# Last stage of a decoder layer: order of the value-output products, their copies and the row weights in the first steps, and the engine of one late subtraction

**Trace summary.** One profiled execution on the slowest core, in us unless ns is written; L12 is line 12 of the kernel. 1 busy time (PEld: TensorE's weight loads), 2 busy tenths in 40 slices (PEclk: granted clock), 3 DMA queues, 4 the chain that ended last, 5 costly groups with the idle time before them and its releaser, 6 DMA issues. The chain is left out here.

```text
span 1292.7 us, 20161 instructions
## 1 busy us (share of the span) xinstructions
PE 1249.5 (97%) x6852; PEld 637.4 (49%) x6852; DVE 780.1 (60%) x1860; ACT 594.0 (46%) x1440; POOL 538.8 (42%) x513
## 2 busy tenths in 40 slices
PE   5999999999999999999999999999998799999997
PEld 2455455445545544554554455455453355445553
DVE  6766357536635753563575366357566577776766
ACT  5643244315324431532443153244357566666664
POOL 1424324503422450343245034224302578878774
PEclk9999999999999999999999999999999899999999
DMA  9700112113011211301121130115030344454332
GB/s 328 261 2 2 33 49 83 33 37 83 13 33 50 82 33 38 74 21 33 50 82 33 41 90 1 33 49 161 19 132 0 90 123 119 113 134 122 94 82 66
DMA packets 128005, 94.56 MB, mean 73 GB/s; under 512 B 105888, under 2 KB 106656, under 8 KB 123936
## 3 DMA queue, kind: packets, MB, share of 16 engines
q1 hardware_dynamic: 127040, 93.18, 25.3%
q10 hardware_dynamic: 864, 0.08, 0.0%
HBM read 44.48 MB, written 24.12 MB: 53 GB/s over the span
## 5 line engine op out<-in xcount | busy, mean ns | idle before, releaser
L70 PE MATMUL bank<-xT,in_w 128*128 128x512 f16 x512 | 194.2, 379 | 4.3 <-DVE work L925 2.3
L72 PE MATMUL bank<-xT,in_w 128*128 128x512 f16 x512 | 194.0, 379 | 0.0
L71 PE MATMUL bank<-xT,in_w 128*128 128x512 f16 x512 | 194.0, 379 | 0.0
L203 POOL TENSOR_TENSOR xn<-xn 128x512 f16<-128x512 f32 x64 | 74.0, 1161 | 156.8 <-ACT xn L199 156.8
L1105 POOL TENSOR_TENSOR hsum<-hsum,hh 128x512 f32<-128x512 f32 x48 | 61.1, 1274 | 164.5 <-DVE hh L960 164.5
L830 ACT ACTIVATE work<-bank 128x512 f16<-128x512 f32 x64 | 37.3, 583 | 160.1 <-PE bank L72 160.1
L852 ACT ACTIVATE hT<-hh 128x512 f16<-128x512 f32 x64 | 40.3, 630 | 142.6 <-DVE hh L960 142.6
L964 DVE SCALAR_TENSOR_TENSOR hT<-hh,hT 128x512 f16<-128x512 f32 x64 | 73.8, 1154 | 44.5 <-ACT hT L852 44.5
L70 PE MATMUL bank<-hT,conv_fc_w 128*128 128x512 f16 x256 | 97.0, 379 | 0.0
L71 PE MATMUL bank<-hT,conv_fc_w 128*128 128x512 f16 x256 | 97.0, 379 | 0.0
L72 PE MATMUL bank<-hT,conv_fc_w 128*128 128x512 f16 x256 | 97.0, 379 | 0.0
(11 more groups left out here) (263 smaller groups left out, 3165.8 us busy)
## 6 DMA issues: line engine op xcount, KB each, us to landing
xs<-in_x_dram SPq DMA_DIRECT2D x8, 1024.0 KB, 5.7
x_scratch<-xs SPq DMA_DIRECT2D x8, 1024.0 KB, 3.9
out_dram<-xs SPq DMA_DIRECT2D x32, 256.0 KB, 2.3
x2t_scratch<-mT SPq DMA_DIRECT2D x7, 1024.0 KB, 3.9
xs<-x_scratch SPq DMA_DIRECT2D x24, 256.0 KB, 3.1
xT<-x2t_scratch SPq DMA_DIRECT2D x4, 1024.0 KB, 5.4
x2T_odd<-x2t_scratch SPq DMA_DIRECT2D x3, 1024.0 KB, 5.1
stage<-in_fc_wT_dram SPq DMA_DIRECT2D x2, 1024.0 KB, 9.4
```

The lines of the kernel that those rows point to most:

```text
L70: pe.matmul(out, l_hi, r_hi, start=start and n == 0, stop=False)
L71: pe.matmul(out, l_hi, r_lo, start=False, stop=False)
L72: mm = pe.matmul(out, l_lo, r_hi, start=False, stop=stop and n == last)
L203: pool.tensor_tensor(xhl[:, s % 2, 1, :], xf[:, s % 2, :], xhl[:, s % 2, 0, :], ALU.subtract)\
```

**Starting point.**

| | us |
|---|---|
| time before, median of 3 (lowest, highest) | 1295.1 (1294.42, 1297.58) |
| profiled execution: time, span | 1294.49, 1292.7 |
| busy in the span: TensorE, VectorE, ScalarE, GpSimd | 1249.5, 780.1, 594.0, 538.8 |
| TensorE busy in 980-990, 990-1000, 1000-1010, 1010-1020, 1020-1030 (10 us each) | 9.82, 7.89, 4.16, 8.46, 8.37 |
| granted TensorE clock in the same | 1.00, 1.00, 0.80, 0.86, 1.00 |
| TensorE busy in 1030-1100 (70 us), 1100-1250 (150 us) | 70.00, 146.99 |
| ScalarE's first exponentials of blocks 1, 2, 3, 4 begin at | 999.31, 1008.86, 1018.48, 1025.95 |

**Reference program.**

```python
x = x + attn(layernorm(x))                              # stages before
q, k, v = heads(layernorm(x) @ Wq + bq), heads(ctx @ Wk + bk), heads(ctx @ Wv + bv)
probs = softmax(where(mask, q @ k.T / 8, -1e30))        # 8 heads, 64 keys
x = x + (probs @ v).reshape(b, t, 512) @ Wo + bo        # rows without a key: no attention
probs8 = softmax(x @ Wg)                                # 8 experts, one is taken
x = x + gate * ((x @ We + be) if place_in_expert < 512 else 0)
```

**Change tried.** The value-output products are spread over steps s = 0 to 3, one batch a step. ScalarE's order in those steps becomes: two copies, eight exponentials, two copies, probabilities (before: four copies, probabilities, exponentials, four copies in s = 0 and 1). VectorE computes the row weights between its second and third subtraction of the step (before: at the step's end). The subtraction for the low halves of the last 512 rows (`xt_lo_part`) goes from GpSimd, in the middle of its step, to VectorE, at the end of its step, and the DMA transposes of those rows are issued one step later.

```diff
--- before.py
+++ after.py
@@ -198,9 +198,9 @@
             act.wait_ge(xn_done, SUBS * n + s + 1)
             act.activation(xhl[:, s % 2, 0, :], xf[:, s % 2, :], ACT.Copy).then_inc(xh_done, 1)
 
-        def xt_lo_part(pool, n, s):
-            pool.wait_ge(xh_done, SUBS * n + s + 1)
-            pool.tensor_tensor(xhl[:, s % 2, 1, :], xf[:, s % 2, :], xhl[:, s % 2, 0, :], ALU.subtract)\
+        def xt_lo_part(eng, n, s):
+            eng.wait_ge(xh_done, SUBS * n + s + 1)
+            eng.tensor_tensor(xhl[:, s % 2, 1, :], xf[:, s % 2, :], xhl[:, s % 2, 0, :], ALU.subtract)\
                 .then_inc(xl_done, 1)
 
         def ln_stats(dve, rows, s):
@@ -1248,7 +1248,7 @@
                     for q in range(2):
                         sp.dma_start(x3T[:, v % 2, q, :, :], x3hl[:, v % 2, q, :], transpose=True)\
                           .then_inc(x3_landed[v % 2], 16)
-                q = s - ROWS7_AT - SUBS - 1
+                q = s - ROWS7_AT - SUBS - 2
                 if 0 <= q < SUBS:
                     transpose_x(sp, ROWS7, q, x2T_last)
                 if real(y):
@@ -1314,9 +1314,8 @@
                 if real(s):
                     product3(pe, S_B[:, :], pairs(rows, m_w[:, s // BSUBS], range(1, KD)), start=False)\
                         .then_inc(s_done, 1)
-                if 0 <= s < B // 2:
-                    value_out(2 * s)
-                    value_out(2 * s + 1)
+                if 0 <= s < B:
+                    value_out(s)
                 if real(v) and real(s):
                     probs_T(v)
                 if real(p):
@@ -1354,6 +1353,12 @@
                 act.activation(vw_w[:, n // PAIRS, 0, n % PAIRS, :], VW_BANK[n % PAIRS][:, :],
                                ACT.Copy, scale=1.0 / V_SCALE).then_inc(p_hi, 1)
 
+            def probs_hi(v):
+                act.wait_ge(pt_tr, v + 1)
+                at_least(act, pv_done, v - 1)
+                act.activation(prT[:, v % 2, 0], PT_B[:, :].rearrange("p (k n) -> p k n", k=KD), ACT.Copy,
+                               scale=PROB_SCALE).then_inc(pt_hi, 1)
+
             def rows3_hi(w):
                 act.wait_ge(t3_tr, w - BY_DMA + 1)
                 act.wait_ge(we_done, w - 1)
@@ -1368,14 +1373,11 @@
                     act.wait_ge(gk_done, y + 1)
                     at_least(act, yb_done, y)
                     act.activation(gbe[:, :], be_row[:, :], ACT.Copy, scale=gf[:, :]).then_inc(gbe_done, 1)
-                if 0 <= s < B // 2:
-                    for c in range(PAIRS):
-                        value_out_hi(2 * PAIRS * s + c)
-                if real(v):
-                    act.wait_ge(pt_tr, v + 1)
-                    at_least(act, pv_done, v - 1)
-                    act.activation(prT[:, v % 2, 0], PT_B[:, :].rearrange("p (k n) -> p k n", k=KD), ACT.Copy,
-                                   scale=PROB_SCALE).then_inc(pt_hi, 1)
+                if real(v) and not 0 <= s < B:
+                    probs_hi(v)
+                if 0 <= s < B:
+                    for c in range(2):
+                        value_out_hi(PAIRS * s + c)
                 if real(s):
                     act.wait_ge(mx_done, s + 1)
                     at_least(act, pt_tr, s - 3)
@@ -1384,9 +1386,11 @@
                         e = act.activation(ex[:, s % 4, h, :], sc[:, s % 2, h, :], ACT.Exp, scale=-1.0,
                                            bias=mx[:, s % 2, h:h + 1], accum_out=su[:, s % 2, h:h + 1])
                     e.then_inc(ex_done, 1)
-                if 0 <= s < B // 2:
-                    for c in range(PAIRS, 2 * PAIRS):
-                        value_out_hi(2 * PAIRS * s + c)
+                if 0 <= s < B:
+                    for c in range(2, PAIRS):
+                        value_out_hi(PAIRS * s + c)
+                    if real(v):
+                        probs_hi(v)
                 if w == BY_DMA - 1:
                     rows3_hi(BY_DMA)
                 if real(w):
@@ -1445,9 +1449,6 @@
                         pool.wait_ge(x_landed[s // SUBS], 16 * (B + 1))
                     r = xr[:, s % RING, :]
                     pool.tensor_tensor(r, r, bo_row[:, :], ALU.add).then_inc(bo_done, 1)
-                q = s - ROWS7_AT - SUBS - 1
-                if 0 <= q < SUBS:
-                    xt_lo_part(pool, ROWS7, q)
                 if real(y):
                     pool.wait_ge(gbe_done, y + 1)
                     pool.wait_ge(y_done, y + 2)
@@ -1481,6 +1482,15 @@
                 dve.scalar_tensor_tensor(vw_w[:, b, 1, c, :], VW_BANK[c][:, :], 1.0 / V_SCALE,
                                          vw_w[:, b, 0, c, :], ALU.mult, ALU.subtract).then_inc(p_evac, 1)
 
+            def row_weights(s):
+                dve.wait_ge(ex_done, s + 1)
+                dve.reciprocal(ri[:, :], su[:, s % 2, :]).then_inc(ri_done, 1)
+                dve.wait_ge(ri_done, s + 1)
+                at_least(dve, pr_done, s - 1)
+
+                dve.tensor_scalar(rw[:, s % 2, :], ri[:, :], attends[:, s:s + 1], None,
+                                  ALU.mult).then_inc(rw_done, 1)
+
             def rows3_stats(p):
                 q = p % 2
                 dve.wait_ge(x2_done, p + 1)
@@ -1527,9 +1537,12 @@
                                              ALU.mult, ALU.subtract).then_inc(sc_done, 1)
                     dve.wait_ge(sc_done, s + 1)
                     dve.tensor_reduce(mx[:, s % 2, :], sc[:, s % 2, :, :], AX.X, ALU.min).then_inc(mx_done, 1)
-                if 0 <= s < B // 2:
-                    for c in range(2 * PAIRS):
-                        value_out_lo(2 * PAIRS * s + c)
+                if 0 <= s < B:
+                    for c in range(2):
+                        value_out_lo(PAIRS * s + c)
+                    row_weights(s)
+                    for c in range(2, PAIRS):
+                        value_out_lo(PAIRS * s + c)
                 if real(v):
                     dve.wait_ge(pt_hi, v + 1)
                     dve.scalar_tensor_tensor(prT[:, v % 2, 1], PT_B[:, :].rearrange("p (k n) -> p k n", k=KD), PROB_SCALE,
@@ -1561,14 +1574,8 @@
                        .then_inc(oh_done, 1)
                 if w == BY_DMA:
                     rows3_lo(BY_DMA + 1)
-                if real(s):
-                    dve.wait_ge(ex_done, s + 1)
-                    dve.reciprocal(ri[:, :], su[:, s % 2, :]).then_inc(ri_done, 1)
-                    dve.wait_ge(ri_done, s + 1)
-                    at_least(dve, pr_done, s - 1)
-
-                    dve.tensor_scalar(rw[:, s % 2, :], ri[:, :], attends[:, s:s + 1], None,
-                                      ALU.mult).then_inc(rw_done, 1)
+                if real(s) and s >= B:
+                    row_weights(s)
                 if real(p) and p < BY_DMA:
                     rows3_stats(p)
                 q = s - ROWS7_AT
@@ -1578,6 +1585,9 @@
                     ln_stats(dve, x7, q)
                 if q == SUBS - 1:
                     ln_var(dve, ROWS7)
+                q = s - ROWS7_AT - SUBS - 1
+                if 0 <= q < SUBS:
+                    xt_lo_part(dve, ROWS7, q)
 
 
         with nc.Block() as block:
```

**Outcome.** Change in run time: -0.31%.

| | before | after |
|---|---|---|
| time, median of 8 runs each (us) | 1295.35 | 1291.61 (1290.70 to 1293.70) |
| ratio, with 95% interval | | 0.9969 [0.9959, 0.9978] |
| profiled execution: time, span | 1294.49, 1292.7 | 1292.91, 1290.8 |
| first scores of the last stage at | 980.18 | 982.60 |
| from there to the span's end | 312.5 | 308.2 |

The kernel is 3.7 us faster by the medians, where about 10 was forecast. The execution profiled before lies 0.9 us under the median of its kernel, the one profiled after 1.3 us above, which is why the two differ by less than the medians do.

What follows compares the result with a forecast made beforehand. The prediction took TensorE to be starved by ScalarE's order in the ramp and by the row-weights loop late. 1295.1 - 7.5 (ramp) - 2.5 (late) = 1285.1, stated as 1285.5 us, range 1281.5 to 1290.5.

Steps and rivals of the forecast that it cites:

- What bounds the ramp: First steps: TensorE waits about 9.0 us for weighted exponentials and 2.1 us for low halves, caused by ScalarE's order.
- the ramp's term: First steps: of 11.1 us of TensorE waits roughly 7.5 us should go, some of it a lower granted clock.
- its own remainders: TensorE waits left: about 1 us on low halves in step two, about 3 us in the fourth or fifth step.
- The late term: Last rows' low part: moving it off GpSimd shortens VectorE's one-hot row; 2.5 us of 3.0 us of waits goes.
- The strongest counter-argument: Steps three and four now carry copies too, giving 9 us back; ends near 1299 us; chance of slower 0.04.

Runs made afterwards that it cites:

- both moves: Kernel after, with GpSimd weighting first in steps 2 to 4 and the last rows' normalisation early on ScalarE, without the step's delay: 1288.33 us, ratio 0.9941.

**Why the forecast had the direction right and the size wrong.**

The main cause of the measured 3.7 us: in the first steps ScalarE takes the exponentials ahead of the probability copy, so softmax s runs while the probabilities of s-1 are being transposed. TensorE's waits there fell from 11.1 to 6.9 us. With only the probability copy put back ahead of the value-output copies and the exponentials on ScalarE, the kernel took 1295.22 us, ratio 0.9994 [0.9985, 1.0004] to the kernel before: the whole gain in time was gone. One batch a step, the early row weights and the moved subtraction bring nothing in the time without it, though the last stage alone was then still 1.2 us shorter than before; whether ScalarE's order would bring the gain without them was not run.

- **What bounds the ramp: right in cause, incomplete in chain.** The forecast saw TensorE waiting for weighted exponentials, and traced them to ScalarE's order and to the row weights. It took the weighting on GpSimd as starting when the row weights are there.
- **The step that failed first: the ramp's term, 7.5 us forecast, 4.2 us measured.** GpSimd takes its instructions in order, and ahead of the weighting stand the row-norm operations of the block two steps older, which wait for VectorE's variance. In the changed kernel the row weights were done at 1004.30 and 1014.51 us and were used 4.55 and 4.56 us later; TensorE's two waits for the weighting, 6.1 us together, ended only when that weighting was done. Of the other engines the forecast names what stands ahead in the program, of GpSimd only the product. It then took 7.5 us where its own remainders leave 11.1 - 1 - 3 = 7.1, the rest as a lower clock that the gaps had brought; the granted clock was 0.83 in the slow 20 us of the ramp (1000 to 1020) before and 0.83 (1010 to 1030) after, so nothing came back there. In the kernel before, the gap was there too (row weights done at 1014.26, weighting at 1016.20 us), only shorter. The Trainium skill, "PSUM — Partial Sum Buffer", section "Engine vs sequencer instructions", states that the queues of ScalarE, VectorE and GpSimd are strict FIFO; the trace agrees, with those 4.55 us in which GpSimd had its operands for the weighting and did not start it.
- **That this was the hold is shown.** With the weighting put ahead of the row-norm operations in three steps, the kernel took 1289.13 us, ratio 0.9949 [0.9933, 0.9966], and the waits of 6.1 us became 2.7 us, now for VectorE's low half of the probabilities: 3.4 us of them were GpSimd's order. Those 2.7 us and the 0.8 us for the second pair of low halves are what the forecast had left standing (about 3 and about 1 us). These two remainders were sized well; the engine left out cost the difference.
- **The late term failed too: 2.5 us forecast, nothing measured.** The forecast said that the subtraction on GpSimd delays VectorE's one-hot row (1.18 us instead of 0.23) and with it the loop through the row weights. The one-hot row did fall to 0.23 us, and TensorE's waits there stayed at 3.1 us after 3.0. Two paths of nearly equal length meet at the row weights, ScalarE's only 0.40 us shorter, and the forecast saw one. The other runs through ScalarE: row normalisation, the last rows' normalisation with its copy, gate row, probability copy, eight exponentials. Freed of the one-hot row, VectorE waited 0.51 us for those exponentials. The row weights came 0.36 us earlier in the step, and GpSimd's power operation, 0.93 us after and 0.55 before, took that back.
- **Shown too.** With the last rows' normalisation moved into a gap of ScalarE, one step later, and the subtraction left on VectorE, TensorE's late waits fell from 3.1 to 0.4 us and the kernel took 1288.34 us, ratio 0.9938 [0.9921, 0.9954]. With the subtraction put back on GpSimd instead, the waits were 3.0 us and the kernel took 1290.99 us, no different from the changed kernel. An earlier place for the normalisation without the step's delay was no gain (1292.50 us): two of the four then waited 4.08 and 3.74 us for DMA transposes out of the same buffer.
- **The strongest counter-argument was not borne out in the whole.** It said that steps three and four, which now carry copies too, give the gain back. Part of that is there: ScalarE's chain is the last 2.7 us of the ramp's waits. But the two copies that stand ahead of the exponentials take 1.06 us, and the ramp's waits fell by 4.2 us in all.

The sum of the traces: 11.1 - 6.9 = 4.2 us from the ramp, 0.1 and 0.3 us lost in the late steps and at the end; these waits make 3.8 us, and from the first scores on the profiled execution is 4.3 us shorter. The other 0.5 us is not placed.

**What to carry to other kernels.**

When operations are reordered across a software pipeline, walk every engine's program in order, also the one that looks idle: here GpSimd, busy 41% of the span, held a finished operand for 4.55 us behind an unrelated wait. Before pricing the removal of a stall, look for the second path that ends at the same instruction, and how much shorter it is; the saving is that difference and no more. And place work into an idle gap only after checking when its buffers come free there.

**What the runs showed of the hardware that was not expected.**

VectorE and GpSimd delayed each other's small operations both ways. Before, VectorE's one-hot row took 1.18 us and ended at 1117.87 us, just after GpSimd's addition that began at 1116.58 and took 1.26. After, GpSimd's power operation on one element a partition took 0.93 instead of 0.55 us when VectorE's subtraction had begun 0.16 us ahead of it. The Trainium skill, "SBUF — State Buffer", section "SBUF: two separate sides", states that the two engines share a port pair, that whoever starts first holds it for its whole instruction, and that a VectorE operation with two SBUF inputs takes it against a GpSimd operation that reads SBUF. The subtraction has two, and in both readings the one that started first kept its usual time (the addition 1.26 us, the subtraction 0.68); no run here separates the port from other reasons.

Far ahead of the change, at the jump back of the loop over batches, TensorE waited 2.25 us before and 2.63 us after. The granted clock behind it was 1.00 before and 0.59 after (columns of a stretch of 4 us: busy times of TensorE, its weight loads, VectorE, ScalarE, GpSimd, then clock, DMA share, GB/s; the first line is of before, the second of after):

```profile
512.00:516.00 4.00, 3.98 (x19) 1.84 (x20) 0.75 (x4) 2.44 (x5) 1.15 (x1) 1.00 0.00 0
```

```profile
512.00:516.00 4.00, 3.13 (x8) 1.20 (x9) 1.33 (x6) 2.23 (x4) 1.15 (x1) 0.59 0.01 2
```

The step that holds this jump took 114.79 us before and 116.38 after, 1.6 us that no instruction of the diff touches. All six profiled kernels with the subtraction on VectorE took 821.2 to 821.4 us from GpSimd's first addition to a partial sum (`hsum`) to its last, the two with it on GpSimd 819.7. The length of the wait alone does not tell them apart: 2.45 us in the kernel with both moves was followed by a clock of 0.57, 2.46 us in the one with the subtraction on GpSimd by 1.00. Why the moved subtraction should bear on it stays open. That it does is not shown either, as there is one trace of each kernel and executions of one kernel differ by more: of the four of the kernel with both moves, two took 1286.92 and 1287.32 us at a mean granted clock of 0.998, two 1289.34 and 1289.47 us at 0.995. If it does, the late part of the change lost some of what the ramp gained.
